# Attention scores of two heads as two row tiles of 64 partitions instead of one zero-padded contraction

**Profiler page.** How to read it: one execution, slowest core, us unless ns; L and a number is a source line. 1 busy time by engine, 2 the same in 40 slices (tenths; PEclk the granted TensorE clock), 3 DMA queues, 4 the chain that set the end, 5 groups by cost and what they waited for, 6 DMA issues and landing times.

```text
span 213.5 us, 4513 instructions; the slowest of 8 cores (205.6 to 213.5 us)
## 1 busy us (share of the span) xinstructions
PE 188.3 (88%) x1684; PEld 93.8 (44%) x1684; DVE 121.1 (57%) x407; ACT 140.2 (66%) x189; POOL 63.2 (30%) x100
## 2 busy tenths in 40 slices
PE   8488945599896999999999999999999999999910
PEld 8486413144341544444445344444454544444410
DVE  4755999845536362675479676455547443352360
ACT  2133332139885888998898677878787678977600
POOL 1940152503664332464057232323232120000000
PEclk9856996569997899999999999999999999999995
DMA  5898957760457577238405821322222204000000
GB/s 129 245 204 147 196 177 194 221 147 2 148 111 228 110 210 175 62 90 208 143 9 162 206 79 60 91 73 79 74 77 74 77 21 128 3 0 3 25 0 14
DMA packets 37101, 23.48 MB, mean 110 GB/s; under 512 B 2158, under 2 KB 36494, under 8 KB 37071
## 3 DMA queue, kind: packets, MB, share of 16 engines
q1 hardware_dynamic: 36640, 22.59, 41.5%
q10 hardware_dynamic: 432, 0.53, 0.9%
HBM read 12.36 MB, written 8.78 MB: 99 GB/s over the span
## 4 chain that ended last, share of the span: by engine, by line
PE 68%; DMA 16%; DVE 5%; SPq 3%; ACT 2%; issue 1%; POOL 1%; DVEq 0%
PE f_po L2352 30%; PE f_sc L2352 26%; DMA f_xt<-in_x_t 8%; DMA f_q_st<-f_q_scr 5%; PE f_px L2352 5%; PE f_px L2430 4%; PE f_px L2391 3%; DMA f_q_scr<-f_tp 3%; ACT f_e_sb L2334 2%; SPq L1693 1%; SPq L1712 1%; DVE f_qk L1850 1%; POOL f_tpk L2173 1%; POOL f_tpk L2171 1%; DVE f_v_low L1857 0%
## 5 line engine op out<-in xcount | busy, mean ns | idle before, releaser
L2334 ACT ACTIVATE f_e_sb<-f_sc 128x1024 f32<-128x1024 f32 x120 | 120.7, 1022 | 33.5 <-PE f_sc L2352 30.1
L2352 PE MATMUL f_sc<-f_q_st,f_k_res 97*128 97x256 bf16 x480 | 74.5, 279 | 4.5 <-DMA f_q_st<-f_q_scr 4.0
L2352 PEld LDWEIGHTS f_sc<-f_q_st,f_k_res 97*128 97x128 bf16 x480 | 41.5, 99 | 44.8 <-issue 27.2
L2352 PE MATMUL f_po<-f_e_sb,f_v_low 128*32 128x256 f32 x480 | 38.2, 391 | 0.0
L2352 PE MATMUL f_po<-f_e_sb,f_v_res 128*16 128x256 f32 x480 | 37.8, 388 | 0.1
L1903 DVE COPY f_o_t<-f_po 128x256 f32<-128x256 f32 x30 | 12.7, 425 | 21.3 <-PE f_po L2352 16.0
L2165 POOL TENSOR_TENSOR f_q_n<-f_qk,f_yy 128x256 f32<-128x256 f32 x7 | 6.0, 858 | 41.2 <-DVE f_yy L1766 41.2
L2171 POOL TENSOR_TENSOR f_tp<-f_q_rest,f_zero 128x256 bf16<-128x256 f32 x15 | 9.5, 637 | 23.8 <-DVE f_q_rest L1977 23.8
L1913 DVE RECIPROCAL f_rden<-f_px 128x32 f32<-128x32 f32 x15 | 5.4, 357 | 19.2 <-PE f_px L2430 19.2
L2352 PEld LDWEIGHTS f_po<-f_e_sb,f_v_low 128*32 128x32 f32 x480 | 9.5, 108 | 12.6 <-issue 12.2
L2352 PEld LDWEIGHTS f_po<-f_e_sb,f_v_res 128*16 128x16 f32 x480 | 8.0, 94 | 13.2 <-issue 12.4
(11 more groups left out here) (160 smaller groups left out, 219.8 us busy)
## 6 DMA issues: line engine op xcount, KB each, us to landing
f_q_st<-f_q_scr SPq DMA_DIRECT2D x15, 384.0 KB, 4.0
f_q_scr<-f_tp SPq DMA_DIRECT2D x15, 192.0 KB, 2.0
f_k_res<-f_k_scr SPq DMA_DIRECT2D x14, 192.0 KB, 3.8
f_k_res<-f_zeros SPq DMA_DIRECT2D x2, 960.0 KB, 19.7
f_q_scr<-f_tp SPq DMA_DIRECT2D x15, 128.0 KB, 1.9
f_k_scr<-f_tpk SPq DMA_DIRECT2D x7, 192.0 KB, 2.3
f_q_scr<-f_tp SPq DMA_DIRECT2D x15, 64.0 KB, 1.7
f_e_sb<-in_x SPq DMA_DIRECT2D x2, 448.0 KB, 13.2
```

Of the source, the lines that this page charges most:

```text
L2334: act.activation(e_sb[:, i % EPAIRS, :].rearrange("p (a x) -> p a x", a=2), sc[:, 2 * (i % 2):2 * (i % 2) + 2, :], ACT.Exp)\
L2352: return pe.matmul(out_, l, r, start=start, stop=stop)
```

**Starting point.**

- median of 3 runs: 213.19 us (212.16 to 214.79)
- the profiled execution's own time: 215.18 us
- its span on the slowest core (core 3): 213.5 us; the other cores 205.6 to 210.8 us
- granted TensorE clock, mean: 0.921 on core 3, 0.946 to 0.964 on the others
- busy: TensorE / its weight loads / VectorE / ScalarE / GpSimd: 188.3 / 93.8 / 121.1 / 140.2 / 63.2 us
- DMA traffic: 37101 packets, 23.48 MB

**Task.**

```python
q_full, k_full, v_full = ...          # layer norm, projection, split in 16 heads of 8
def step(carry, i):
    qcur, prev, attn, cw, temp, done = carry
    qp = qcur @ lq_w.T + lq_b
    kp = k_full @ lk_w.T + lk_b
    vp = v_full @ lv_w.T + lv_b
    sq = _ln(qp, lnc_w) * tscale
    sk = _ln(kp, lnd_w)
    scores = jnp.einsum('bhqd,bhkd->bhqk', sq, sk) * inv_sqrt_e
    probs = jax.nn.softmax(scores, axis=-1)
    iter_out = jnp.einsum('bhqk,bhkd->bhqd', probs, vp)
    diff = jnp.mean(jnp.abs(iter_out - prev))      # over all 8 batches
    ...                                            # window, temperature, convergence
    return (qcur + iter_out, ...)
...
x = x + (attn_out @ Wo.T + bo) * silu(ffn(xn))
```

**Patch.** Two heads of a pair no longer share a contraction of 97 rows. The even head has rows 0 to 48 (48 of keys or queries and one of the shift), the odd head rows 64 to 112. A score matmul contracts only the 49 rows of its head, and the matmuls of the even and odd head alternate. The key tensor has half the columns, the fills with zeros and their waits go, and each stack of queries is loaded by two DMAs instead of one. Instruction counts of the score matmuls (480) and their shapes of output stay.

```diff
--- before.py
+++ after.py
@@ -114,8 +114,10 @@
 PREPARED = {b: max(AT[0, b] * NPAIR - LEAD_IN, 0) for b in range(2, NB)}
 
 ADDED = 4
-SHIFT_ROW = WIN_ROW
-ROWS_ALL = WIN_ROW + 1
+HEAD_ROWS = NJ * HD
+ROW_TILE = 64
+ROWS_ALL = ROW_TILE + HEAD_ROWS + 1
+assert HEAD_ROWS < ROW_TILE
 
 STRAIGHT_LAYERS = LAYERS.index("ident") + 1
 UNMIXED = LAYERS.index("blocks") + 1
@@ -1536,7 +1538,7 @@
             return xt[:, b * T:(b + 1) * T].rearrange("p (q d) -> p q d", q=QT)
 
         mine = [sb(f"mine{i}", [P, QT, D]) for i in (1, 2)]
-        k_res = sb("k_res", [ROWS_ALL, NB, H * T], BF16)
+        k_res = sb("k_res", [ROWS_ALL, NB, NPAIR * T], BF16)
         v_res = sb("v_res", [P, NTS, 2, GH * VA])
         v_low = sb("v_low", [P, NTS, 2, GH, 2 * VA])
         q_st = sb("q_st", [ROWS_ALL, QBUF, NPAIR * T], BF16)
@@ -1566,7 +1568,6 @@
             sb(n, [P, NTS]) for n in ("v1", "y1", "v2", "y2", "y12", "tmp", "ln_rows"))
         temps, tsc, tsv, tst = (sb(n, [P, ITERS]) for n in ("temps", "tsc", "tsv", "tst"))
         zero = sb("zero", [P, 1])
-        zeros = sb("zeros", [WIN_ROW // 2, T], BF16)
         eps = sb("eps", [P, 1])
         shift = sb("shift", [P, 1])
         wkd = sb("wkd", [P, D])
@@ -1615,7 +1616,7 @@
             sem(n) for n in ("xt_in", "shift_made", "weights_in", "ones_ready"))
         dve_step, pool_step, act_step = sem("dve_step"), sem("pool_step"), sem("act_step")
         pe_prep, act_prep, pool_prep = sem("pe_prep"), sem("act_prep"), sem("pool_prep")
-        zeros_ready, scales_ready = (sem(n) for n in ("zeros_ready", "scales_ready"))
+        scales_ready = sem("scales_ready")
         xn_ready, pj_full, pj_copied, ends_set = (
             sem(n) for n in ("xn_ready", "pj_full", "pj_copied", "ends_set"))
         mv_ready, rows_guessed = sem("mv_ready"), sem("rows_guessed")
@@ -1625,8 +1626,7 @@
         u_squared, u_var, u_guessed, u_refined = (sem(n) for n in ("u_squared", "u_var", "u_guessed", "u_refined"))
         qn_ready, qt_full, q_high, qt_copied, parts_ready = (
             sem(n) for n in ("qn_ready", "qt_full", "q_high", "qt_copied", "parts_ready"))
-        k_zeroed, later_zeroed, side_rows, shift_row = (
-            sem(n) for n in ("k_zeroed", "later_zeroed", "side_rows", "shift_row"))
+        side_rows, shift_row = sem("side_rows"), sem("shift_row")
         k_stored = [sem(f"k_stored{i}") for i in range(2)]
         q_stored = [sem(f"q_stored{i}") for i in range(2)]
         k_loaded = [sem(f"k_loaded{i}") for i in range(2)]
@@ -1638,6 +1638,14 @@
 
         block = ctx.enter_context(nc.Block())
 
+        def tile_rows(e):
+
+            return slice(ROW_TILE * e, ROW_TILE * e + HEAD_ROWS)
+
+        def shift_at(e):
+
+            return slice(ROW_TILE * e + HEAD_ROWS, ROW_TILE * e + HEAD_ROWS + 1)
+
         def bank_of(task):
             if task[0] == "p":
                 name, i = P_BANKS[task[1]]
@@ -1673,14 +1681,8 @@
             sp.dma_start(x_sb[:, 0:half, :], x[0:half * P, :].rearrange("(n p) d -> p n d", p=P)).then_inc(x_in[0], 16)
             sp.dma_start(x_sb[:, half:NTS, :], x[half * P:NTS * P, :].rearrange("(n p) d -> p n d", p=P)).then_inc(x_in[1], 16)
             sp.dma_start(xt[:, :], x_t[:, 0:NTS * P]).then_inc(xt_in, 16)
-            sp.dma_start(k_res[SHIFT_ROW:ROWS_ALL, :, :], ones_row[:, 0:NB, :]).then_inc(side_rows, 16)
-            sp.wait_ge(zeros_ready, 1)
-            some = zeros[:, :].unsqueeze(1)
             for e in range(2):
-
-                sp.dma_start(k_res[e * NJ * HD:(e + 1) * NJ * HD, 2:, :]
-                             .rearrange("r b (c e t) -> r (b c) e t", e=2, t=T)[:, :, 1 - e, :],
-                             some.to_broadcast([WIN_ROW // 2, (NB - 2) * NPAIR, T])).then_inc(later_zeroed, 16)
+                sp.dma_start(k_res[shift_at(e), :, :], ones_row[:, 0:NB, 0:NPAIR * T]).then_inc(side_rows, 16)
             sp.dma_start(x_mine[:, :, :], x_own.rearrange("(n p) d -> p n d", p=P)).then_inc(mine_in, 16)
             for to, of in ((row_s[:, 2 * D:], rows[:, 2 * D:]), (ident_b[:, :], ident_bf), (m2_s[:, :], m2),
                            (hit_s[:, :], first_hit)):
@@ -1697,14 +1699,10 @@
             def load_k(b):
 
                 sp.wait_ge(k_stored[b % 2], 16 * len(BANDS) * (b // 2 + 1))
-                if b < 2:
-                    sp.wait_ge(k_zeroed, b + 1)
+                stacked = k_scr[b].rearrange("(c e r) j t -> e (r j) c t", c=NPAIR, e=2)
                 for e in range(2):
-
-                    rows_e = slice(e * NJ * HD, (e + 1) * NJ * HD)
-                    stacked = k_scr[b].rearrange("(c r) j t -> (r j) c t", c=NPAIR)
-                    sp.dma_start(k_res[rows_e, b, :].rearrange("r (c e t) -> r c e t", e=2, t=T)[:, :, e, :],
-                                 stacked[rows_e]).then_inc(k_loaded[b % 2], 16)
+                    sp.dma_start(k_res[tile_rows(e), b, :].rearrange("r (c t) -> r c t", c=NPAIR), stacked[e])\
+                      .then_inc(k_loaded[b % 2], 16)
 
             def store_q(qi):
                 sp.wait_ge(parts_ready, qi + 1)
@@ -1718,15 +1716,17 @@
                 if s >= QBUF:
 
                     sp.wait_ge(sc_full, NPAIR * (s - QBUF + 1))
-                sp.dma_start(q_st[0:WIN_ROW, s % QBUF, :].rearrange("r (c t) -> r c t", c=NPAIR),
-                             q_scr[qi].rearrange("(c r) j t -> (r j) c t", c=NPAIR))\
-                  .then_inc(q_loaded[s % QBUF], 16)
+                stacked = q_scr[qi].rearrange("(c e r) j t -> e (r j) c t", c=NPAIR, e=2)
+                for e in range(2):
+                    sp.dma_start(q_st[tile_rows(e), s % QBUF, :].rearrange("r (c t) -> r c t", c=NPAIR), stacked[e])\
+                      .then_inc(q_loaded[s % QBUF], 16)
 
 
             sp.wait_ge(shift_made, 1)
-            sp.dma_start(q_st[SHIFT_ROW:ROWS_ALL, :, :].rearrange("r b (c t) -> r (b c) t", t=T),
-                         shift_bf[SHIFT_ROW:ROWS_ALL, :].unsqueeze(1).to_broadcast([1, QBUF * NPAIR, T]))\
-              .then_inc(shift_row, 16)
+            for e in range(2):
+                sp.dma_start(q_st[shift_at(e), :, :].rearrange("r b (c t) -> r (b c) t", t=T),
+                             shift_bf[shift_at(e), :].unsqueeze(1).to_broadcast([1, QBUF * NPAIR, T]))\
+                  .then_inc(shift_row, 16)
             for b in range(2):
                 store_k(b)
                 store_q(b)
@@ -1750,7 +1750,6 @@
         def _(dve):
             steps = Steps(dve, dve_step)
             dve.memset(zero[:, :], 0.0)
-            dve.memset(zeros[:, :], 0.0).then_inc(zeros_ready, 1)
             dve.memset(v_low[:, :, :, :, 0:VA], 0.0)
 
             dve.memset(w_all[:, 2 * D:].rearrange("p (h x) -> p h x", h=H)[:, :, VA - 1], 0.0)
@@ -2125,9 +2124,6 @@
             steps = Steps(pool, pool_step)
             no = zero[:, :].to_broadcast([P, T])
 
-            def zeroed(b):
-                pool.memset(k_res[0:WIN_ROW, b, :].bitcast(F32), 0.0).then_inc(k_zeroed, 1)
-
             pool.memset(ones[:, :], 1.0).then_inc(ones_ready, 1)
             pool.wait_ge(ones_ready, 1)
             pool.memset(eps[:, :], EPS).then_inc(pool_prep, 1)
@@ -2145,8 +2141,6 @@
             steps.done(last)
             steps.wait()
             pool.tensor_scalar(wide[:, 0, :], wide[:, 0, :], QK_SCALE, None, ALU.mult).then_inc(pool_prep, 1)
-            zeroed(0)
-            zeroed(1)
 
             def square(b):
 
@@ -2474,25 +2468,23 @@
                 r, b = STEPS[s]
                 pair = 2 * FOURS[c // 2] + c % 2
                 if c == 0:
-                    pe.wait_ge(q_loaded[s % QBUF], 16 * (s // QBUF + 1))
+                    pe.wait_ge(q_loaded[s % QBUF], 32 * (s // QBUF + 1))
                     if r == 0:
                         pe.wait_ge(k_loaded[b % 2], 32 * (b // 2 + 1))
                     if s == 0:
-                        pe.wait_ge(shift_row, 16)
-                        pe.wait_ge(side_rows, 16)
-                    if s == 2:
-                        pe.wait_ge(later_zeroed, 32)
+                        pe.wait_ge(shift_row, 32)
+                        pe.wait_ge(side_rows, 32)
                 if i >= 2:
                     pe.wait_ge(exp_done, i - 1)
                 else:
 
                     pe.wait_ge(pj_copied, max(t for t in range(NTS) if P_BANKS[t] == ("sc", 2 * i + 1)) + 1)
-                for e in range(2):
-                    h = 2 * pair + e
-                    for k in range(QT):
+                for k in range(QT):
+                    for e in range(2):
+                        rows = slice(ROW_TILE * e, ROW_TILE * e + HEAD_ROWS + 1)
                         last = mm(sc[:, 2 * (i % 2) + e, k * T:(k + 1) * T],
-                                  k_res[:, b, h * T + k * P:h * T + (k + 1) * P],
-                                  q_st[:, s % QBUF, pair * T:(pair + 1) * T])
+                                  k_res[rows, b, pair * T + k * P:pair * T + (k + 1) * P],
```

(1 more changed line is left out.)

**Effect.** Faster: a run takes 8.3% less time than it did.

The changed kernel takes 195.48 us (median of 4 runs, 194.10 to 196.97); the ratio to the kernel before is 0.9166, with a 95% interval of 0.9025 to 0.9307. It is faster by about 18 us. Ratios here are of executions in which no group of cores was held back at a lower clock, so they can differ a little from the ratio of the medians over all runs.

A forecast was written before the change was run, and what follows sets the result against it. It took ScalarE to bound the loop after the change: 126.6 us of exponentials, 12 of other work and about 5 of stalls make 144 instead of about 155 us; with 1 us saved ahead, it forecast 202 us, range 196 to 212.

The forecast's parts named there:

- Tiles would overlap, as the output matmuls' column tiles did: In the score matmuls: the two row tiles work at the same time, as output matmuls of 390 ns start 71 ns apart.
- the time without overlap at about 212 us: Case against a gain: row tiles do not overlap, weight loads add no cost, and the whole kernel takes about 212 us.
- 0.28 us for four: In each head pair: four score matmuls at 71 ns spacing take about 0.28 us, making TensorE's pair 0.85 us plus tasks.
- The new limit is ScalarE, at 1.055 us a pair: In the loop: ScalarE's exponentials, 1.055 us each, set the pace once TensorE's pair falls to 0.85 us plus tasks.
- The loop that I put at 144 us: Loop to the last exponential: 126.6 us of exponentials, 12 of other ScalarE work, about 5 of stalls, against about 155.
- TensorE saves 32 us and two thirds are lost to ScalarE: In the loop: TensorE by itself would have saved 32 us, but two thirds are lost to the new limit, ScalarE.
- Ahead of the loop 1 us: Before the loop: zeros, 1.9 MB of transfers and two GpSimd fills go, and query loading may shrink; counted as 1 us.

**Why the prediction was right on the overlap, wrong on the new limit, and short in size.**

The change splits the score matmuls of two heads, formerly 97 rows with half of the keys zero, into two row tiles of 49 rows each. I forecast 202 us (196 to 212), from 213.19; measured were 195.48, half a microsecond under the range, a gain of 18 us instead of 11. (The terms of the sum, 11 us in the loop and 1 ahead of it, give 201 us, not 202.)

**The main cause of the gain is the overlap of the two row tiles.** With the same layout and loads but the four score matmuls in the whole array, so that nothing can overlap, the kernel took 212.93 us, against 195.48 with tiles; as ratios to the kernel before, 0.988 and 0.917. The four matmuls of a pair go from 0.54 to 0.32 us. Pairs 25 to 120 took 123.88 us before, 123.88 us without the overlap, and 108.30 us with it. The Trainium skill, "TensorE: Matmul & The Clock Gate", Part 3 on packing small matmuls, says that matmuls in different tiles run side by side and start about 4 ns apart; the trace agrees, with 3 ns.

**Tiles would overlap, as the output matmuls' column tiles did: right.** I had put the time without overlap at about 212 us, and 212.93 was measured. I took the output matmuls' average spacing of 71 ns and got 0.28 us for four, where 0.32 us was measured: two turns of about 0.11 us and 0.1 us until the outputs start, where before it was four turns and the same 0.1 us.

**The new limit is ScalarE, at 1.055 us a pair: this step failed.** It had been read from four exponentials that together took 4.22 us in the trace before. They were partly waiting for TensorE, whose pair took 1.11 us then (by the records they start 0.97, 1.11 and 1.11 us apart, and ScalarE idled 0.09 us ahead of the last two): the duration of a row of back-to-back instructions is not the engine's own step when another engine feeds it. ScalarE's own step shows in the timeline of the kernel after where it lags behind:

```profile
75.71 5.61 ACT L2328 ACTIVATE f_e_sb<-f_sc 128x1024 f32<-128x1024 f32 x6 [0.20 <-PE f_sc L2346]
...
83.07 2.83 ACT L2328 ACTIVATE f_e_sb<-f_sc 128x1024 f32<-128x1024 f32 x3
```

One lasts 1.02 us but overlaps the next: (2.83 - 1.02) / 2 is 0.905 us, and (5.61 - 1.02) / 5 is 0.918. The records of the trace before have steps of 0.903 us too, at the few places where ScalarE had fallen behind. So the term should have been 0.905, hardly above TensorE's 0.886 (mean over the pairs without a small task or a wait), and with TensorE's small tasks on top TensorE stays the limit. With half of each exponential left out, the kernel still took 194.95 us. The loop that I put at 144 us was counted from 46.3 us, which is the second exponential (the first started at 42.0); counted so, it took 141.3 us on the slowest core after the change, against 155.4 before, and 137.6 in the median of the cores. That 144 came so near is luck: with 0.905 us for ScalarE's step the same sum gives 126 us. The oversized step stood in for TensorE's small tasks, which the sum did not hold.

**TensorE saves 32 us and two thirds are lost to ScalarE: wrong in both figures.** (From 0.54 to 0.28 us for 120 pairs would be 31 us.) TensorE's saving is 0.218 us for each of 120 pairs, 26 us; by the medians of the cores the loop gave 14.8 us of them (15.6 less 0.8). At most 1.7 us of the rest were lost to ScalarE in the 96 pairs from the 25th on.

In these 96 pairs TensorE's saving is 20.9 us, and they gave 15.6. Of the difference, 3.6 us (37 times 96 ns) is a cost that I did not have. After a small task in the whole array, the first score matmul in a row tile starts 96 ns later than it used to. Timeline of core 6 before the change:

```profile
150.04 0.66 PE L2430 MATMUL f_px<-f_layer_s,f_o_t 128*128 128x128 f32 x4
150.54 0.60 PE L2352 MATMUL f_sc<-f_q_st,f_k_res 97*128 97x256 bf16 x4
```

and after it:

```profile
148.51 0.66 PE L2424 MATMUL f_px<-f_layer_s,f_o_t 128*128 128x128 f32 x4
149.09 0.39 PE L2346 MATMUL f_sc<-f_q_st,f_k_res 49*128 49x256 bf16 x4
```

It is 0.50 us from the task's start to the scores before, 0.58 us after (493 and 588 ns in the records), and 37 times in these pairs small tasks stand ahead of scores. With all four score matmuls in one row tile, where this change of tiling is there and no overlap, pairs 25 to 120 took 127.28 us on the cores at full clock, 3.4 us more than the 123.88 before the change. The Trainium skill, "TensorEngine Tiling (Array Packing)", Key Properties, says that a change of tiling mode drains the engine; the trace agrees, with 96 ns for the change from the whole array to row tiles, and with the scores in the whole array it was 493 ns again.

The other 1.7 us are mostly in a few steps without a small task, 8 to 10 on each core, which are longer than the rest by about 1.3 us together. Most of them wait for an exponential, one or two for a load of queries. With half of each exponential left out, on six of the eight cores all steps without a task took 0.88 to 0.90 us but one, and that one waited for its queries and took 0.95 to 1.80 us, which gave most of the gain back.

The first 24 pairs gave nothing (32.7 us before, 33.6 after). The queries of the third step are made and loaded in a chain that does not run on TensorE's time, so a faster TensorE waits for them longer, and after the wait its clock is at the lower level. Timeline of core 6 before the change:

```profile
60.85 0.61 PE L2352 MATMUL f_sc<-f_q_st,f_k_res 97*128 97x256 bf16 x4 [0.65 <-DMA f_q_st<-f_q_scr]
```

and after it:

```profile
59.87 0.39 PE L2346 MATMUL f_sc<-f_q_st,f_k_res 49*128 49x256 bf16 x4 [2.08 <-DMA f_q_st<-f_q_scr]
...
61.00 0.60 PE L2346 MATMUL f_sc<-f_q_st,f_k_res 49*128 49x256 bf16 x4
```

and its stretch from 60 to 64 us (the last three columns are clock, DMA share, GB/s):

```profile
60.00:64.00 4.00, 4.00 (x32) 1.28 (x28) 1.85 (x7) 2.38 (x3) 2.17 (x3) 0.57 0.81 200
```

The idle time ahead of the matmuls grew from 0.65 to 2.08 us, the group at 61.00 takes 0.60 us instead of 0.39, and the granted clock of the stretch is 0.57 (before the change 1.00). On the eight cores this wait was 0.3 to 1.9 us before and 1.9 to 2.5 us after, and all of TensorE's idle time in the first 24 pairs grew from 2.2 to 5.0 us in the median; this and the lower clock behind it took the 5.2 us that the overlap saves there. How they share it was not worked out, and how much would come back with earlier queries was not tried.

**Ahead of the loop 1 us: right in kind, low in size.** With the work with zeros put back at its old places, the kernel took 198.74 us against 195.48, and its first score matmul started 1.9 us later.

**What to carry to other kernels.**

Two matmuls of 49 rows each, on partitions from 0 and from 64 and into different banks, ran in the time of one here; a contraction padded with zeros throws this away. Expect to give back about 0.1 us each time that row tiles follow a matmul in the whole array, so keep tiled work in long runs. And take an engine's own step only from places where it has a backlog: elsewhere a row of instructions goes at the pace of the engine that feeds it, as ScalarE's 1.055 us did, where 0.905 was its own.

**What the runs showed of the hardware that I had not expected.**

- With all four score matmuls of 49 rows in the same row tile, six of the eight cores of the profiled execution ran most of the loop at a granted clock of 0.50 (1.2 GHz) with TensorE busy 100% of the time, and took about 304 us (296 on one); two cores, running the same program, had 1.00 from 44 to 200 us and took 211 us. In the changed kernel, with 49 rows in each of two tiles, and with 112 rows in the whole array, the clock went back to 1.00 after each early fall. TensorE's busy share alone does not tell which level a core has: from 100 to 180 us it was busy for 80.00 of 80 us on a core at 0.50 and on a core at 1.00. What sets the cores apart is not settled by these runs.
- Matmuls of two row tiles start together even when the program has both of one tile ahead of both of the other (7 ns apart, 195.54 us in all). "TensorE: Matmul & The Clock Gate" of the Trainium skill says in its Part 3 that matmuls start and end in program order; the measurement differs on the starts, since ordered starts would need three turns of 0.11 us and two were seen. (The records do not tell the tile of a matmul; that two in the same tile start no closer than 0.108 us is from the kernel with all four in one tile.)
